# Decoder layer on eight cores: cross-attention K ahead of V by two groups, loads in a new order, norm weight applied after the transpose

### What is the reference?

```python
# per batch element: x 128x512, ctx 128x512, mask 128x128
x = x + self_attn(layernorm(x), Wq, Wk, Wv, Wo)        # 32 q heads, 8 kv heads of 16, rope, causal
h = layernorm(x)
xn = h * rsqrt(mean(h * h) + 1e-5) * ln_weight         # rmsnorm with a weight per column
q = xn @ w_q.T;  k = ctx @ w_k.T;  v = ctx @ w_v.T     # 32 heads of 128, each w_ is 4096x512
s = where(mask, q @ k.T + position_bias, -inf)         # position_bias 32x128x128
x = x + h + where(mask, softmax(s), 0) @ v @ w_out.T
n = layernorm(x)
x = x + n @ ffn_weight.T + ffn_bias + lora(n)          # lora for the adapter of this batch element
```

### What was edited?

K is projected two groups ahead of V, and the loads, the splits, the copies out of the banks and the steps of the self-attention are re-ordered to match. The turn (transposes) of the self-attention's q and k comes before K0 instead of after it. x and the constants are loaded from ScalarE's queue, no longer ahead of the first weights on SyncE's. The position bias comes in eight loads of 256 KB, each behind its Q group's weights, in place of two of 1 MB; GpSimd adds the mask to two of them before the attention begins (four before) and to the others two groups ahead. The norm weight is no longer spread over 128 rows by a DMA: it lies as four columns in the constants, and VectorE multiplies it in as it copies the transposed rows out of the bank (ScalarE made that copy). The low parts of the output weights of group 5 move one step later on VectorE and on GpSimd.

```diff
-PROJ = [(k, g) for g in range(GROUPS) for k in "KV"] + [("Q", g) for g in range(GROUPS)]
+PROJ = [("K", 0), ("K", 1)]
+for _g in range(GROUPS):
+    PROJ = PROJ + [("K", _g + 2)] * (_g + 2 < GROUPS) + [("V", _g)]
+PROJ = PROJ + [("Q", g) for g in range(GROUPS)]
...
-LOADS = [("SQ", 0), ("SKV", 0)] + PROJ[:2 * GROUPS - 4] + [("SO", 0)] + PROJ[2 * GROUPS - 4:2 * GROUPS + 4]
+LOADS = [("SQ", 0), ("SKV", 0), ("K", 0), ("K", 1)]
+for _g in range(GROUPS):
+    LOADS = LOADS + [("SO", 0)] * (_g == 4) + [("V", _g)] + [("K", _g + 2)] * (_g + 2 < GROUPS)
+LOADS = LOADS + [("Q", g) for g in range(4)]
 for _g in range(GROUPS):
     LOADS = LOADS + [("O", _g)] + [("Q", _g + 4)] * (_g + 4 < GROUPS)
...
-        pb = [sb(f"pb{i}", [P, GROUPS // 2 * D]) for i in range(2)]
+        pb = [sb(f"pb{g}", [P, D]) for g in range(GROUPS)]
...
         @block.sync
         def _(sp):
-            sp.dma_start(acc[:], x).then_inc(s_x, 16)
-            sp.dma_start(cst[:], consts).then_inc(s_const, 16)
...
-                if (kind, g) == ("K", 5):
-                    sp.dma_start(lnw_b[:], lnw.partition_broadcast(P)).then_inc(s_lnw, 16)
...
-                if (kind, g) == ("Q", 0):
-
-                    sp.wait_ge(s_pv, 1)
-                    sp.dma_start(pb[0][:], posbias[0]).then_inc(s_pb[0], 16)
-                if (kind, g) == ("Q", 2):
+                if kind == "Q":
+
+                    sp.wait_ge(s_pv, g // TILES + 1)
+                    sp.dma_start(pb[g][:], posbias[g]).then_inc(s_pb[g], 16)
+                if (kind, g) == ("Q", 3):
                     sp.dma_start(st_i[:], starts.partition_broadcast(LROWS)).then_inc(s_small, 16)
                     sp.dma_start(lora_in[:], lora).then_inc(s_lora, 16)
-                if (kind, g) == ("O", 0):
-
-                    sp.wait_ge(s_pv, 2)
-                    sp.dma_start(pb[1][:], posbias[1]).then_inc(s_pb[1], 16)
-                if (kind, g) == ("Q", 4):
+                if (kind, g) == ("Q", 5):
 
                     sp.wait_ge(s_s, BLK)
                     sp.dma_start(ffn_w[:], ffn).then_inc(s_ffn, 16)
...
         @block.tensor
...
             plain_product(bO[:, 0:2 * P], ("SKV", 0), xT, p_skv)
+            self_turn()
             project("K", 0)
-            self_turn()
             s_scores(0)
-            project("V", 0)
             project("K", 1)
             s_probs_t(0)
-            project("V", 1)
+            project("K", 2)
             s_probs_t(1)
-            project("K", 2)
+            project("V", 0)
             s_scores(1)
             s_probs_t(2)
+            project("K", 3)
+            s_probs_t(3)
+            project("V", 1)
+            s_probs_t(4)
+            s_values(0)
+            project("K", 4)
+            s_probs_t(5)
             project("V", 2)
...
+            project("K", 6)
             pe.wait_ge(o_norm, 1)
             plain_product(bW[:], ("SO", 0), soT, p_so)
-            project("K", 6)
-            project("V", 6)
+            project("V", 4)
+            project("K", 7)
             pe.wait_ge(xn_done, 2)
             transposes(row, bJ, EC, x_t)
-            project("K", 7)
+            project("V", 5)
+            project("V", 6)
             project("V", 7)
             project("Q", 0)
...
         @block.scalar
...
+            act.dma_start(acc[:], x).then_inc(s_x, 16)
+            act.dma_start(cst[:], consts).then_inc(s_const, 16)
...
-            rows_out(2)
...
         @block.vector
...
             def values_out(g):
                 dve.wait_ge(proj_done, PROJ.index(("V", g)) + 1)
-                v.tensor_copy(V[:, g * D:(g + 1) * D], bP[1][:]).then_inc(v_out, 1)
+                v.tensor_copy(V[:, g * D:(g + 1) * D], bP[PROJ.index(("V", g)) % 2][:]).then_inc(v_out, 1)
...
-            dve.wait_ge(s_lnw, 16)
             dve.wait_ge(hadd, 1)
-            v.scalar_tensor_tensor(out=row[:], in0=row[:], scalar=rms[:, 0:1], in1=lnw_b[:],
-                                   op0=ALU.mult, op1=ALU.mult).then_inc(xn_done, 1)
+            v.tensor_scalar(row[:], row[:], rms[:, 0:1], None, ALU.mult).then_inc(xn_done, 1)
+            values_out(4)
+            lows("V", 5)
+
+            dve.wait_ge(x_t, 2)
+            v.tensor_tensor(blocks(xT[:], EC), blocks(bJ[:], EC),
+                            cst[:, C_LNW:C_LNW + EC].unsqueeze(2).to_broadcast([P, EC, P]), ALU.mult).then_inc(x_out, 1)
+            lows("V", 6)
+            values_out(5)
+            lows("V", 7)
             values_out(6)
-            lows("V", 7)
             values_out(7)
...
-            late = [(), (("O", 0),), (("O", 1),), (("O", 2),), (("O", 3),), (("O", 5),)]
+            late = [(), (("O", 0),), (("O", 1),), (("O", 2),), (("O", 3),), ()]
...
             c_add_max(last)
+            lows("O", 5)
             c_out_lo(last - 2)
...
         @block.gpsimd
...
-            for g in range(GROUPS - 1):
+            for g in range(5):
                 lows("V", g)
             rsqrt(1)
             rms_factor()
-            lows("V", GROUPS - 1)
-            for g in range(GROUPS // 2):
-                bias_mask(g)
+            for g in range(5, GROUPS):
+                lows("V", g)
+            bias_mask(0)
+            bias_mask(1)
...
-            late = [(), (("O", 0),), (("O", 1),), (("O", 2),), (("O", 3),), (("O", 5),), (), (("O", 6), ("O", 7))]
+            late = [(), (("O", 0),), (("O", 1),), (("O", 2),), (("O", 3),), (), (("O", 5),), (("O", 6), ("O", 7))]
...
```

More of the change, by code:

```diff
@@ L54, with build @@
 C_SINQ, C_COSK, C_SINK = C_COSQ + SD, C_COSQ + 2 * SD, C_COSQ + 3 * SD
-NCONST = C_COSQ + 4 * SD
-def build(nc, x, ctxt, loads, posbias, mask, lnw, ffn, ffn_bias, lora, starts, consts, out):
+C_LNW = C_COSQ + 4 * SD
+NCONST = C_LNW + EC
+def build(nc, x, ctxt, loads, posbias, mask, ffn, ffn_bias, lora, starts, consts, out):
     with ExitStack() as ctx:
@@ L100, in build @@
         rms, mhalf = sb("rms", [P, 1]), sb("mhalf", [P, 1])
-        lnw_b, bias_b = sb("lnw_b", [P, D]), sb("bias_b", [P, D])
+        bias_b = sb("bias_b", [P, D])
         mask8 = sb("mask8", [P, P], U8)
@@ L139, in build @@
             "x_loaded", "consts_loaded", "ctx_loaded", "small_loaded", "lora_loaded"))
-        s_lnw, s_bias, s_mask, s_ffn = (sem(n) for n in ("lnw_loaded", "bias_loaded", "mask_loaded", "ffn_loaded"))
-        s_pb = [sem(f"posbias_loaded{i}") for i in range(2)]
+        s_bias, s_mask, s_ffn = (sem(n) for n in ("bias_loaded", "mask_loaded", "ffn_loaded"))
+        s_pb = [sem(f"posbias_loaded{g}") for g in range(GROUPS)]
         s_out = sem("out_stored")
@@ L255, in _ @@
                     sp.dma_start(cT[:], ctxt).then_inc(s_ctx, 16)
-                if (kind, g) == ("K", 5):
-                    sp.dma_start(lnw_b[:], lnw.partition_broadcast(P)).then_inc(s_lnw, 16)
                 if kind == "SO":
                     sp.dma_start(mask8[:], mask).then_inc(s_mask, 16)
-                if (kind, g) == ("Q", 0):
-                    sp.wait_ge(s_pv, 1)
-                    sp.dma_start(pb[0][:], posbias[0]).then_inc(s_pb[0], 16)
-                if (kind, g) == ("Q", 2):
+                if kind == "Q":
+                    sp.wait_ge(s_pv, g // TILES + 1)
+                    sp.dma_start(pb[g][:], posbias[g]).then_inc(s_pb[g], 16)
+                if (kind, g) == ("Q", 3):
                     sp.dma_start(st_i[:], starts.partition_broadcast(LROWS)).then_inc(s_small, 16)
                     sp.dma_start(lora_in[:], lora).then_inc(s_lora, 16)
-                if (kind, g) == ("O", 0):
-                    sp.wait_ge(s_pv, 2)
-                    sp.dma_start(pb[1][:], posbias[1]).then_inc(s_pb[1], 16)
-                if (kind, g) == ("Q", 4):
+                if (kind, g) == ("Q", 5):
                     sp.wait_ge(s_s, BLK)
                     sp.dma_start(ffn_w[:], ffn).then_inc(s_ffn, 16)
-                if (kind, g) == ("Q", 6):
-                    sp.dma_start(bias_b[:], ffn_bias.partition_broadcast(P)).then_inc(s_bias, 16)
+            sp.dma_start(bias_b[:], ffn_bias.partition_broadcast(P)).then_inc(s_bias, 16)
             for i in range(2):
@@ L413, in _ @@
             plain_product(bO[:, 0:2 * P], ("SKV", 0), xT, p_skv)
+            self_turn()
             project("K", 0)
-            self_turn()
             s_scores(0)
-            project("V", 0)
             project("K", 1)
             s_probs_t(0)
-            project("V", 1)
+            project("K", 2)
             s_probs_t(1)
-            project("K", 2)
+            project("V", 0)
             s_scores(1)
             s_probs_t(2)
+            project("K", 3)
[5 more added lines that the diff above has]
+            s_probs_t(5)
             project("V", 2)
[L426 to L429, removed]
+            s_probs_t(6)
+            project("K", 5)
+            s_probs_t(7)
             project("V", 3)
[L431 to L436, removed]
             s_values(1)
             self_turn_sums()
-            project("V", 5)
+            project("K", 6)
```

(88 more changed lines are left out.)

### Where does the old version spend its time?

The page is one execution under the profiler, slowest core; times in us unless marked ns, Lnnn a source line. Parts: engine busy times, 40 slices in busy tenths (PEclk is TensorE's granted clock), DMA queues, the critical chain, the costliest instruction groups (busy, mean ns, idle before and its releaser), DMA issues.

```text
span 166.8 us, 2864 instructions; the slowest of 8 cores (164.9 to 166.8 us)
## 1 busy us (share of the span) xinstructions
PE 150.5 (90%) x1060; PEld 129.6 (78%) x1060; DVE 104.3 (63%) x168; ACT 77.5 (46%) x198; POOL 76.2 (46%) x69
## 2 busy tenths in 40 slices
PE   0279978999799999999999999999999999599973
PEld 0135966999498997588999999989899988488653
DVE  0302639966957752675610368766675799989974
ACT  3101088791929622507101429846272948656410
POOL 4200025450322360527950021658585699979640
PEclk9999999999999999999999999999999999999999
DMA  6699999999979999999799999999999930000001
GB/s 114 182 323 337 329 334 335 313 316 344 337 193 286 353 355 310 318 282 294 258 262 401 311 327 319 341 329 167 307 359 338 357 143 0 4 0 2 0 0 63
DMA packets 11934, 41.46 MB, mean 249 GB/s; under 512 B 1568, under 2 KB 1952, under 8 KB 11536
## 3 DMA queue, kind: packets, MB, share of 16 engines
q1 hardware_dynamic: 11920, 41.28, 78.1%
HBM read 41.01 MB, written 0.26 MB: 247 GB/s over the span
## 4 chain that ended last, share of the span: by engine, by line
PE 79%; DVE 11%; DMA 5%; issue 2%; ACT 1%; SPq 0%; DVEq 0%; ACTq 0%
PE bank L329 34%; PE bank L318 7%; DMA ring<-in_wSQ 5%; DVE WL L229 4%; PE bank L308 4%; PE bank L482 4%; PE bank L456 4%; PE bank L301 3%; PE bank L304 3%; PE bank L289 3%; PE bank L501 3%; PE bank L495 3%; PE bank L498 3%; PE bank L467 2%; DVE WL L908 2%
## 5 line engine op out<-in xcount | busy, mean ns | idle before, releaser
L229 POOL TENSOR_TENSOR WL<-ring,WH 128x512 fp32r<-128x512 f32 x32 | 45.8, 1453 | 51.3 <-ACT WH L565 51.3
L229 DVE TENSOR_TENSOR WL<-ring,WH 128x512 fp32r<-128x512 f32 x32 | 35.3, 1136 | 1.8 <-ACT WH L565 1.8
L565 ACT ACTIVATE WH<-ring 128x1024 fp32r<-128x1024 f32 x32 | 31.8, 1049 | 0.0
L329 PEld LDWEIGHTS bank<-cT,ring 128*128 128x128 f32 x256 | 29.4, 192 | 1.5 <-issue 1.3
L329 PE MATMUL bank<-cT,ring 128*128 128x128 f32 x256 | 30.0, 276 | 0.0
L329 PE MATMUL bank<-xT,ring 128*128 128x128 f32 x256 | 29.7, 275 | 0.0
L329 PEld LDWEIGHTS bank<-xT,ring 128*128 128x128 f32 x256 | 29.4, 192 | 0.3
L968 POOL TENSOR_TENSOR cP<-cP,crec 128x512 f32<-128x512 f32 x8 | 8.7, 1087 | 24.1 <-DVE crec L854 24.0
L565 ACT ACTIVATE KT<-bank 128x512 f32<-128x512 f32 x8 | 4.8, 597 | 24.9 <-PE bank L329 24.9
L598 ACT ACTIVATE sP<-sP,smax 128x128 f32<-128x128 f32 x32 | 12.4, 389 | 3.0 <-DVE smax L719 3.0
L642 ACT ACTIVATE cP<-cP,cmax 128x128 f32<-128x128 f32 x32 | 12.4, 392 | 2.4 <-DVE cmax L846 2.4
(11 more groups left out here) (118 smaller groups left out, 227.6 us busy)
## 6 DMA issues: line engine op xcount, KB each, us to landing
ring<-in_wK SPq DMA_DIRECT2D x16, 512.0 KB, 14.6
ring<-in_wV SPq DMA_DIRECT2D x16, 512.0 KB, 14.2
ring<-in_wQ SPq DMA_DIRECT2D x16, 512.0 KB, 15.5
ring<-in_wO SPq DMA_DIRECT2D x16, 512.0 KB, 17.2
pb<-in_posbias SPq DMA_DIRECT2D x2, 1024.0 KB, 16.2
ring<-in_wSQ SPq DMA_DIRECT2D x2, 512.0 KB, 8.0
ring<-in_wSO SPq DMA_DIRECT2D x2, 512.0 KB, 17.2
ffn_w<-in_ffn SPq DMA_DIRECT2D x1, 1024.0 KB, 20.1
```

Source lines behind the costliest of these rows:

```text
L229: e_.tensor_tensor(chunk(WL[j % SETS], e, n), chunk(r, e, n), chunk(WH[j % SETS], e, n).bitcast(F32), ALU.subtract)\
L329: i = mm(chunk(out, h, P), chunk(r, e)[:, h * P:(h + 1) * P], chunk(rhs, e, P), start=(e, h) == (0, 0), stop=(e, h) == (EC - 1, GH - 1))
L565: return nc.scalar.activation(dst, src, ACT.Copy)
```

### What were the times without the change?

| what | value |
|---|---|
| time, median of 2 runs | 168.42 us (168.21 to 168.62) |
| the profiled execution: its own time, its span | 168.9 us, 166.8 us |
| spans of the eight cores | 164.9 to 166.8 us |
| granted TensorE clock, every core | 1.000 |
| busy: TensorE, VectorE, ScalarE, GpSimd | 150.5, 104.3, 77.5, 76.2 us |
| moved by DMA | 41.46 MB, mean 249 GB/s |
| the chain that ended last, by engine | PE 79%, DVE 11%, DMA 5%, issue 2%, ACT 1% |

### What did the forecast say?

TensorE was taken to bound the kernel (busy 150.5 of 166.8 us), so only its gaps could close. Terms 0.5 + 0.2 + 1.0 + 1.3 - 0.5 = 2.5 us gave 165.9 us, range 163.8 to 168.2.

### Did it help?

Change in run time: +1.2%.

| | before | changed |
|---|---|---|
| time, median | 168.87 us (10 runs) | 170.87 us (11 runs, 170.14 to 171.64) |
| ratio to the kernel before | | 1.012, 95% interval 1.0099 to 1.0141 |
| the profiled execution: its own time, its span | 168.9, 166.8 us | 170.1, 168.0 us |
| spans of the eight cores | 164.9 to 166.8 us | 166.5 to 168.0 us |
| busy: TensorE, VectorE, ScalarE, GpSimd | 150.5, 104.3, 77.5, 76.2 us | 150.9, 104.0, 76.8, 78.1 us |

The account below looks back on a forecast made before the run.

Parts of the forecast that it names:

- The start: First weights issued ahead of x and constants, now from another queue: the 1.8 us wait for them shrinks, counted 0.5 us.
- Turning q and k ahead of K0: Before the first scores: copies run under K0, removing 0.9 us, but about 0.7 us waiting for rotated q; net 0.2.
- K two groups ahead: K1 and K2 ahead of V0: 0.6 us for V0's low part and about half of 0.9 for copied probabilities go, 1.0.
- the splits held back at V5 to V7: V5, V6, V7 follow each other, their splits behind the second norm on VectorE and GpSimd: 0.5 us of new waits.
- The split of group 5 behind the copy: Near the end, VectorE's 3.3 us split moves behind the copy TensorE awaits 1.8 us; part returns when due: 1.3 gained.
- The slower outcome that was named: Held-back splits stall all three V products by 3.3 us, less 2.5 gained; loads slipping too, about 172 us; slower 0.04.

### Why was the prediction wrong?

**The main cause.** The changed kernel is 1.2% slower because x and the constants were taken from the head of the weights' queue and put on ScalarE's queue beside it. In one queue they went ahead of the weights and landed 3.0 and 2.8 us after issue; beside the weights they took 6.5 and 9.5 us. TensorE's first transpose needs both, the normalised x and the constants' identity matrix, and started at 10.7 us in place of 6.5; x alone would have held it until about 10.0 us, by an estimate from the trace (VectorE's normalised x was ready at 9.8 us in place of 6.3). With these two loads alone put back, the changed kernel took 167.62 us, ratio to the kernel before 0.9945 (the changed kernel: 1.012); with these two loads alone moved in the kernel before, it took 171.63 us, ratio 1.0188. That is 3.0 us one way and 3.2 the other. The queue itself is not slow: with the weights held back until both had landed, the constants came in 3.1 us from ScalarE's queue. Nor is it the issuing engine: with the weights of q on ScalarE's queue and the small loads on SyncE's, the constants took 8.3 us and the ratio was 1.0088.

The Trainium skill (DMA: Bandwidth & Descriptors, Queues, rings and completion order) says that each DMA engine goes round-robin between the queues it has work for, packet by packet. The traces agree in kind: the constants took 8.3 to 9.5 us on the slowest core in the three kernels in which weights came from another queue beside them, and 2.8 to 3.2 us in the others. They show the landing times and not the turns themselves. The same page of the Trainium skill (Issuing engines are not separate DMA queues) says that a second issuing engine saves only issue time; here that was 0.9 us, the weights being issued at 0.74 us in place of 1.65.

**Step by step.**

- *The start: 0.5 us gained.* This step failed, in sign and size: 3.0 us lost. The prediction said itself that the same bytes share the same engines and that x may land later, but it asked only what the wait of 1.8 us for q's weight would shrink to. It did shrink to nothing. What was not asked is who else waits: before q's product TensorE needs x (through VectorE's norm, GpSimd's power and ScalarE's copy) and the constants, and their 0.4 MB had landed about 3 us after issue only by going ahead of 1 MB of weights. Nor was there 1.8 us to win: q's weight landed only 1.0 us behind ScalarE's copy of the transposed x (9.2 and 8.2 us), and five of the eight cores did not wait for that weight at all.
- *Turning q and k ahead of K0: 0.2 us.* Held. With the small loads put back, the stretch from the end of the self-attention's k and v product to the end of the first scores took 6.5 us (17.56 to 24.07) against 6.8 (17.46 to 24.28), so 0.3. The wait of 0.9 us for the copied k is gone and one of 0.5 us for the rotated q is new.
- *K two groups ahead: 1.0 us, less 0.5 for the splits held back at V5 to V7.* Held: from the first scores to the end of Q7's projection the kernel with the small loads put back took 109.4 us against 110.1, so 0.7 where 0.5 was forecast. The waits for V0's low part (0.6) and for the copied self-attention probabilities (0.9) went, and the held-back splits made a wait of only 0.2, in V7. That wait is the only idle time of TensorE from 50 to 85 us there; the kernel before had none.
- *The split of group 5 behind the copy: 1.3 us.* Failed: 0.0. With the small loads put back and the split in its old place the ratio was 0.9944, with the split behind the copy 0.9945. The wait of 1.8 us for the probabilities turned into one of 1.4 us, a few steps on, for the low part of the attention's output, which now stands behind the split on VectorE. VectorE is nearly full in either order (busy for 16.9 of the 17 us from 142 to 159 with the split behind the copy, for 16.4 with it in its old place), so a new order of its work gave nothing. The prediction named the return ("part returns when that split comes due") and priced the part at 0.5 of 1.8.
- *The slower outcome that was named* was a stall of all three V products, at 172 us. The time went that way, but not by that mechanism: the stall was 0.2 us. Nor does 172 follow from its terms; one stall of 3.3 us less the 2.5 gives 169.2 us, three give 175.8.

In sum 2.0 us were forecast for all but the start and 0.9 measured (0.6 to 1.3), and 0.5 for the start where 3.0 were lost. What is not settled is how much each of the other parts (bias in eight loads, norm weight in the constants) gives; neither shows in a wait, and neither was run alone. Nor were x and the constants moved one without the other, so their shares of the 3.0 us rest on the estimate above.

### What carries over to other kernels?

A second DMA queue is no priority: a small load that TensorE's first instruction needs belongs at the head of the same queue as the bulk, not on an idle engine's queue beside it (3.0 us here, for 0.9 us of earlier issue). When a move shortens one wait, list everything the waiting instruction needs and where each now stands. On an engine that is busy nearly throughout a stretch, moving work behind one deadline puts it in front of the next, so price the move by both. And read a wait on every core before counting on it: the 1.8 us stood on one core of eight.

### What did the runs show of the hardware?

- From issue to landing, over all cores of all profiled executions, x (256 KB, rows of 2 KB) took 2.6 to 3.7 us and the constants (160 KB, rows of 1.3 KB) 2.6 to 3.5 us alone or ahead in one queue, and 4.6 to 7.0 and 6.4 to 9.5 us beside a second queue with weights. On the slowest cores of the kernel before and the changed one the bandwidth of the first 10 us stayed about the same (176 and 186 GB/s).
- TensorE's first products do not run at one pace. The eight passes of q's product start 0.85 us apart at first and 0.43 us apart later, though the granted clock in the rows stands at 1.00 of 2.4 GHz throughout. The Trainium skill (TensorE: Matmul & The Clock Gate, What's actually happening) has the array begin at 1.2 GHz, half speed, and rise once it is busy; the pace agrees with a factor of two, the granted clock in the rows does not show it.
- What the slow passes cost differs from core to core, and when TensorE starts does not settle it. q's product and the self-attention's k and v product together took 7.0 to 8.4 us on the eight cores of the kernel before (started at 8.2 to 9.3 us), 7.0 to 8.2 in the changed kernel (11.1 to 12.5) and 7.2 to 8.5 with the queues swapped (9.9 to 11.8). So the 0.7 us by which they differ on the two slowest cores (8.1 and 7.4) is within the spread.
- The granted clock can fall in the middle of the kernel. With the weights held back, one core's TensorE idled for 2.9 us up to 29.3 us; its granted clock was 1.00 up to 28 us and 0.70 on average from 31 to 36 us, between the levels of 2.4 and 1.2 GHz and so at the lower one for a part of the time, and 32 passes that take 3.6 us at 1.00 took 5.4 us.
